# Sum over destinations in a graph network: every other column unsplit, in 32-bit matmuls with weighted one-hots

**Profiler page.** The page is one execution under the profiler, slowest core; times in us unless marked ns, Lnnn a source line. Parts: engine busy times, 40 slices in busy tenths (PEclk is TensorE's granted clock), DMA queues, the critical chain, the costliest instruction groups (busy, mean ns, idle before and its releaser), DMA issues.

```text
span 2648.2 us, 49552 instructions
## 1 busy us (share of the span) xinstructions
PE 2319.8 (88%) x13014; PEld 2164.4 (82%) x13015; DVE 1489.9 (56%) x2507; ACT 1067.5 (40%) x1833; POOL 966.6 (37%) x1124
## 2 busy tenths in 40 slices
PE   3777889869999999999999887889698979979899
PEld 1455789869999989999999885677598879978899
DVE  6655577643444444434434437777446777678634
ACT  4212422323444444444434336666232355357421
POOL 4676200025555565555555548778200000000000
PEclk9999999989999999999999998999899989989999
DMA  6000105346566555655655558787502010011103
GB/s 212 17 0 0 47 27 213 142 160 196 185 184 197 187 192 199 197 180 181 203 182 185 178 184 259 246 248 248 172 18 95 18 42 0 12 56 64 48 12 106
DMA packets 122475, 350.49 MB, mean 132 GB/s; under 512 B 30520, under 2 KB 31500, under 8 KB 122358
## 3 DMA queue, kind: packets, MB, share of 16 engines
q1 hardware_dynamic: 79973, 219.37, 23.9%
q0 software_dynamic: 42448, 130.46, 16.8%
HBM read 261.33 MB, written 92.26 MB: 134 GB/s over the span
## 4 chain that ended last, share of the span: by engine, by line
PE 48%; DMA 22%; DVE 10%; issue 8%; ACT 4%; SPq 4%; DVEq 2%; POOL 1%; ACTq 0%; POOLq 0%
PE ps L1577 26%; PE ps L1646 12%; DMA messages<-land 11%; DMA land<-in_L_gnn_W_rel 8%; PE ps L1712 4%; DMA land<-messages,stage 3%; PE ps L1568 3%; PE ps L1787 1%; DVE xw L1536 1%; SPq L556 1%; DVE h_act L1162 1%; SPq L570 1%; POOL land L796 1%; DVE w_a L1075 1%; DVE land L1175 1%
## 5 line engine op out<-in xcount | busy, mean ns | idle before, releaser
L1577 PE MATMUL ps<-w_a,h_t 128*128 128x384 f32 x4968 | 927.9, 344 | 12.3 <-DVE h_t L1081 6.7
L1577 PEld LDWEIGHTS ps<-w_a,h_t 128*128 128x128 f32 x4968 | 882.0, 191 | 19.1 <-issue 9.8
L1646 PE MATMUL ps<-xw,agg_w 128*128 128x384 f32 x2500 | 463.1, 346 | 36.6 <-DVE agg_w L1184 30.6
L1479 DVE TENSOR_TENSOR h_t<-ps,h_t 128x256 fp32r<-128x256 f32 x408 | 172.2, 422 | 561.9 <-ACT h_t L1008 560.5
L1646 PEld LDWEIGHTS ps<-xw,agg_w 128*128 128x128 f32 x2500 | 450.5, 194 | 45.6 <-issue 39.3
L1577 PE MATMUL ps<-xw,h_t 128*128 128x384 f32 x2448 | 446.2, 339 | 0.1
L1577 PEld LDWEIGHTS ps<-xw,h_t 128*128 128x128 f32 x2448 | 423.4, 189 | 0.6 <-issue 0.6
L1008 ACT ACTIVATE h_t<-ps 128x256 fp32r<-128x256 f32 x408 | 156.9, 385 | 533.7 <-PE ps L1577 418.4
L701 POOL DMA_INDIRECT stage<-slot_table,stage x171 | 176.6, 1033 | 218.9 <-DMA stage<-inv_table,stage 179.3
L796 POOL DMA_INDIRECT land<-messages,stage x192 | 228.6, 1190 | 64.6 <-issue 31.2
L1568 PE MATMUL ps<-ident,land 128*128 128x128 f32 x1122 | 159.1, 279 | 89.7 <-DVE land L1088 44.6
(11 more groups left out here) (217 smaller groups left out, 2207.0 us busy)
## 6 DMA issues: line engine op xcount, KB each, us to landing
land<-in_L_gnn_W_rel SPq DMA_DIRECT2D x198, 384.0 KB
messages<-land SPq DMA_DIRECT2D x136, 384.0 KB
land<-x_state SPq DMA_DIRECT2D x40, 384.0 KB, 3.1
messages<-land SPq DMA_DIRECT2D x9, 1536.0 KB, 16.9
land<-in_L_gnn_W SPq DMA_DIRECT2D x10, 1152.0 KB
x_state<-land SPq DMA_DIRECT2D x30, 384.0 KB, 2.3
adj<-x_state SPq DMA_DIRECT2D x10, 384.0 KB, 3.2
h_act<-x_state SPq DMA_DIRECT2D x1, 3840.0 KB, 12.8
```

Source lines behind the costliest of these rows:

```text
L1479: dve.tensor_tensor(h_t[:, 1, 2 * g:2 * g + 2, :], turn_group(g).rearrange("p (k n) -> p k n", k=2), h_t[:, 0, 2 * g:2 * g + 2, :].bitcast ...
L1577: ins = pe.matmul(acc(h), h_t[:, a, k, :], w[:, b, k, h * HF:(h + 1) * HF], start=(k == 0 and a == 0 and b == 0), stop=(stop and k == KB - ...
L1646: ins = pe.matmul(ps[:, 2 + 2 * u + h, 0:wide], at, xw[:, c, b, h * HF:h * HF + wide], start=first, stop=last, skip_group_check=True)
```

**Timings so far.**

| what | value |
|---|---|
| time, median of three | 2645.05 us |
| profiled execution, its own time | 2650.04 us |
| its span | 2648.2 us |
| granted TensorE clock, mean | 0.962 |
| busy in the span: TensorE / VectorE / ScalarE / GpSimd | 88% / 56% / 40% / 37% |
| the sums of this stage: first and last start | 1586.1 us and 1871.5 us |
| data rate in the stage | 243 to 261 GB/s |

**Task.**

```python
def _graph_encoder(x, edge_index, edge_type, W_rel, W_root, b_rgcn, W_gcn, b_gcn):
    n = x.shape[0]
    src, dst = (edge_index[0], edge_index[1])
    ones = jnp.ones((src.shape[0],), dtype=x.dtype)
    seg = edge_type * n + dst
    agg = jax.ops.segment_sum(x[src], seg, num_segments=N_REL * n)
    cnt = jax.ops.segment_sum(ones, seg, num_segments=N_REL * n)
    mean = agg.reshape(N_REL, n, -1) / jnp.maximum(cnt, 1.0).reshape(N_REL, n, 1)
    h1 = jnp.einsum('rni,rio->no', mean, W_rel) + x @ W_root + b_rgcn
    ...
```

**Change tried.** On the columns with k = 0 and 2 of every four, neither part is made. VectorE makes a one-hot that holds the edge weight instead of one, and TensorE multiplies it in float32 by the landed rows themselves. Columns 1 and 3 are computed as before, but one-hots are now made one at a time. The landed row of an even column is read by TensorE, so its slot comes free four columns of VectorE's work later.

```diff
+        weight_hot = edge[:, 1:3, 0:P]
...
+        def split_column(k):
+
+            return k % 2 == 1
...
-                        pool.wait_ge(Q.ylow, i * (2 * LAND) + (u * LAND + b + 1))
+                        pool.wait_ge(Q.ylow, i * (2 * LAND) + (u * LAND + b + (1 if split_column(b) else QUAD + 1)))
...
-                    for k in range(QUAD):
+                    for k in (1, 3):
                         j = column(first_col[t], q, visits[t], k)
                         act.wait_ge(Q.yready, q * QUAD + (k + 1))
                         act.wait_ge(Q.ymm, q * QUAD + (k + 1))
...
-                        if k % DUO == 0:
-                            j = column(first_col[t], q, visits[t], k, ECP - DUO)
-                            dve.wait_ge(Q.ymm, q * QUAD + (k + DUO + QUAD))
-                            dve.tensor_tensor(visit_hot[:, k:k + DUO, :], iota_n[:, t * P:(t + 1) * P].unsqueeze(1).broadcast_to([P, DUO, P]),
-                                              edge[:, 0, ds(j, DUO)].unsqueeze(2).broadcast_to([P, DUO, P]), ALU.is_equal)
                         j = column(first_col[t], q, visits[t], k)
-                        dve.wait_ge(Q.yhigh, q * QUAD + (k + 1))
+                        dve.wait_ge(Q.ymm, q * QUAD + (k + 1 + QUAD))
+                        if not split_column(k):
+                            dve.tensor_scalar(weight_hot[:, k // 2, :], iota_n[:, t * P:(t + 1) * P], edge[:, 0, ds(j, 1)],
+                                              edge_weight[:, ds(j, 1)], ALU.is_equal, ALU.mult).then_inc(Q.ylow, 1)
+                            continue
+                        dve.tensor_scalar(visit_hot[:, k, :], iota_n[:, t * P:(t + 1) * P], edge[:, 0, ds(j, 1)], None, ALU.is_equal)
+                        dve.wait_ge(Q.yhigh, q * 2 + (k // 2 + 1))
                         dve.scalar_tensor_tensor(part(1, q, k), landed(q, k), edge_weight[:, ds(j, 1)],
                                                  part(0, q, k).bitcast(F32), ALU.mult, ALU.subtract).then_inc(Q.ylow, 1)
...
-            dve.sem_inc(Q.ylow, 2 * LAND)
+            dve.sem_inc(Q.ylow, 2 * LAND + QUAD)
...
                         pe.wait_ge(Q.ylow, q * QUAD + (k + 1 + LAND))
-                        for b in range(2):
+                        if split_column(k):
+                            for b in range(2):
+                                for h in range(2):
+                                    ins = pe.matmul(acc[h], visit_hot[:, k, :], part(b, q, k)[:, h * HF:(h + 1) * HF],
+                                                    start=False, stop=True, skip_group_check=True)
+                        else:
+                            pe.wait_ge(Q.yready, q * QUAD + (k + 1))
                             for h in range(2):
-                                ins = pe.matmul(acc[h], visit_hot[:, k, :], part(b, q, k)[:, h * HF:(h + 1) * HF],
+                                ins = pe.matmul(acc[h], weight_hot[:, k // 2, :], landed(q, k)[:, h * HF:(h + 1) * HF],
                                                 start=False, stop=True, skip_group_check=True)
                         ins.then_inc(Q.ymm, 1)
```

**After the run.** Slower: a run takes 2.2% more time than it did.

The changed kernel takes 2697.3 us (median of 10 runs, 2683.25 to 2713.94) beside 2642.5 us for the kernel before (10 runs, 2618.36 to 2654.73): 1.0224 times, with a 95% interval of 1.0182 to 1.0267 (the ratio is that of the means, 2698.1 and 2638.9 us). The profiled execution has a span of 2674.1 us.

The account below looks back on a forecast made before the run. The prediction bounded the stage by TensorE's busy time and the gather-slot round trip, together 295 to 305 us against 286. It added 15 us to 2645 us for 2660 us, range 2632 to 2698 us.

Parts of the forecast that it names:

- the likeliest case: Whole kernel: a time within 1% of the kernel before, given a chance of 0.55.
- VectorE and ScalarE are relieved: In the stage: half of ScalarE's 171.1 us and half of VectorE's 182.1 us go, together 177 us of busy time.
- An even column costs TensorE 1.3 to 1.5 us: Sums on TensorE: two 32-bit multiplications of 0.33 to 0.37 us, two passes each, against 0.96 us a column; 32 to 46 us more.
- one of two limits on the stage: TensorE's busy time in the stage, put at 270 to 285 us; both limits together put the stage at 295 to 305 us.
- The strongest way to the slower side: Sums on TensorE: 0.41 us per 32-bit multiplication, 1.65 us a column, TensorE needing 308 us plus waits; kernel about 2685 us.
- round trip of 9.8 us: Gather slots: wait for a column five back, hand-offs and one more issue serve six columns, 1.6 us each, 300 us for 184.
- the other limit: TensorE's busy time in the stage, sums and dense products together, put at 270 to 285 us.
- a little back from shorter queues: Gathers in the stage: relieved splits and shorter queues were to give back a little time, with no size stated.

**Why the prediction was right in its mechanism and too low in its time.**

The forecast was 2660 us, within 1% of the kernel before the likeliest case, and a range of 2632 to 2698 us. Measured were 2697.3 us beside 2642.5 us, a ratio of 1.0224 (1.0182 to 1.0267): clearly slower, at the very top of the range, and the loss is 55 us where 15 were forecast.

**The main cause is the late release of the gather slots.** An even column is now multiplied straight from its slot, and the gather that refills the slot waits until VectorE is four columns further, which itself needs the column five back to have landed and been split (a column is 128 edges, gathered into one of eight slots). With that release alone put into the kernel before, and all its arithmetic unchanged, the sum over destinations (the stage of the change) went from 285.4 to 332.6 us (332.4 us in the changed kernel) and the kernel took 2684.62 us, 1.0184 times (1.0114 to 1.0254).

Point by point:

- *VectorE and ScalarE are relieved, by 177 us less a few for the one-hots, and neither can be the bound.* Right that neither is the bound; they lost 71 and 83 us of busy time in the stage, somewhat less, mainly because the one-hots made singly took 31.1 + 26.0 = 57 us and not 45. None of it shortened the stage: the relieved engines wait for rows that have not landed (ScalarE 210.8 us).
- *An even column costs TensorE 1.3 to 1.5 us, and TensorE is busy for 270 to 285 us of the stage.* Right: packed, that is back to back, an even column takes 1.31 us and an odd, split one 0.70 us, and TensorE was busy for 278 us, 40 us more than before.
- *TensorE's busy time, taken as a whole, is one of two limits on the stage.* It hardly was. With the 32-bit multiplications alone in the kernel before, TensorE was busy for 32 us more, and the stage took 289.6 us instead of 285.4 and the kernel 1.0011 times (0.9982 to 1.0041). The added time went into what had been waits.
- *The strongest way to the slower side was a dearer 32-bit multiplication, for 2685 us.* The time came out there and beyond, but not by that way: the multiplication was no dearer than estimated.
- *The late release makes a round trip of 9.8 us (issue, landing, split, next issue) serve six columns, 1.6 us a column, so the stage takes about 300 us.* The mechanism is right, and the trip too, but this is the step that failed by its size: the stage took 332.4 us. The sum counted trips alone and kept TensorE's dense products in the other limit, as if they always ran beside the trips; they partly add to them. The first tile (of 128 destination nodes), with 52 columns and no block of dense products among them, took 86.3 us, 1.66 us a column, as the sum has it. The other nine tiles, 132 columns, would by the same 9.8 us for six columns take an estimated 216 us; they took 246.1 us, and each of them has a block of 36 dense products, 6.5 to 7.8 us long. So about 30 of the 32 us missing from the forecast lie in the tiles with a block, 3.4 us a block, or half of it. In the tile whose chain is shown, the chain runs through 8.3 us of TensorE (the block, the turns and the first 32-bit column) and then two trips of 10.2 and 11.9 us.

Why a block holds the ring up can be read in the code and the waits. During a block TensorE finishes no column, and VectorE may make a one-hot only when the column four back is multiplied, so it stops, and with it stop the releases of slots. VectorE waited for the 32-bit multiplications nine times, 30.9 us in all. Before it waited for the sums nine times too, 26.8 us, but then a gather could run eight columns ahead of the splits; after, one into an even slot can run only five ahead. With the late release alone in the kernel before, the first tile took 84.3 us and the other nine 248.3 us, against 74.5 and 210.8 us in the kernel before.

That it is the trip, and not a fixed cost, is shown by the distance: with even slots freed by the low part of the column eight, five and four back, all else as before, the stage took 285.4, 332.6 and 378.3 us (the last in a single run).

A third of the loss stays with the earliest wait that is allowed. With the changed kernel's even slots freed as soon as TensorE had multiplied them, the stage took 302.1 us and the kernel 1.0072 times (1.0039 to 1.0106). With the same hold put alone into the kernel before, it took 303.4 us and 1.0099 times (1.0059 to 1.014). So about 17 us are the price of TensorE reading from the ring at all, since it reads late, behind its dense products: with the hold alone the first tile took 73.7 us (74.5 before), and the whole 19 us were lost in the nine tiles with a block, 229.7 us against 210.8. About 30 us are the price of expressing "TensorE is done" through VectorE's progress.

What stays open: no run takes the dense products out of the way or adds slots, so what a block costs is read from the tiles and not from an experiment. And the stage explains 47 us, while the runs give 48 to 71 us (0.0182 to 0.0267 of 2642.5 us). No run separates the small rest, and nothing else in the two traces answers to it; the start of the stage varies by 30 us between executions of the same code.

**What to carry to other kernels.**

Before an intermediate copy is taken out, ask who used to free its source and who does now: a split that looks like overhead also releases the landing buffer early, and without it the buffer lives as long as the slowest reader. Where the order of work makes the reader pause (here 7 us of dense products per tile), part of the pause (here half) adds to the latency loop, and the forecast should sum along one period of the chain, pause included, and not keep the two in separate totals. If a slot must be held by the last reader, wait on that reader's own count; borrowing another engine's progress cost 30 us here.

**What the runs showed of the hardware that had not been expected.**

**The clock of TensorE fell with the starved ring.** The granted clock in the stage, each with its length: 0.99 in 290 us with the 32-bit multiplications alone, 0.95 in 285 us before, 0.93 in 332 us after, 0.86 in 333 us with the late release alone, 0.78 in 378 us with the release four back. These are means over a stretch at the two levels of 1.2 and 2.4 GHz. Among these five, the more of the stretch TensorE was idle (21, 48, 54, 75 and 95 us), the lower they were; the hold alone does not fit that order, with 0.95 and 66 us of idle time in 305 us. The Trainium skill (TensorE: Matmul & The Clock Gate, What's actually happening) says that the gate is set by how busy the engine has recently been, and by that rule the five traces agree in direction. The 36 dense products of a tile took 6.37 us at the start of the chain shown, at a granted clock of 1.00, and 7.59 us one tile later, at 0.83:

```profile
1728.52:1734.89 6.37, 6.37 (x38) 6.34 (x38) 3.90 (x7) 1.88 (x2) 3.51 (x3) 1.00 0.67 188
1759.10:1766.69 7.59, 7.59 (x39) 7.55 (x38) 3.90 (x7) 1.88 (x2) 4.73 (x5) 0.83 0.60 177
```

So where such a block lies in the chain, a late gather can cost a second time, 1.2 us here. How much of the stage's 47 us is the clock, and how much of its added work the kernel with the 32-bit multiplications alone got back by a fuller one, no run separates.

**A gather's landing hardly got quicker at a lower data rate.** From issue to landing the median was 4.7 us at 250 GB/s before and 4.5 us at 214 GB/s after, 4.5 us too with the release four back at 189 GB/s. The forecast had counted on a little back from shorter queues. By the fit in the Trainium skill (DMA: Bandwidth & Descriptors, Anatomy of one DMA) of about 2.0 us fixed plus the bytes at 436 GB/s, 384 KB would land in an estimated 2.9 us; these gathers of 3 KB rows took 4.5 us at the median and 3.8 us at the least, and the measurement decides.
